# Sixteen-head local attention and eight experts on eight cores: a second weight quarter converted to bfloat16 in DRAM, and conversions by column halves

## The chip, the cores and the metric

The program runs on the eight cores of one Trainium2 chip, as two dies of four. Every core works on its own batch element, 2048 tokens of width 1024, with its own copy of all weights in device memory, and exchanges nothing with the others. The time is that of the slowest core in device microseconds; the runs of before gave a median of 1391.97 us (1390.81 to 1398.81, three runs).

## The reference

```python
xn = layernorm(x)                                  # (8, 2048, 1024)
# attention: 16 heads of 64, windows of 256 queries, keys from 128 before to 128 behind the window
q, k, v = split(xn @ w_qkv.T + b_qkv)
attn = softmax(q @ k_window.T / 8) @ v_window
a = attn @ w_proj.T + b_proj
# eight experts, the best two of each token
logits = xn @ gate_w.T + gate_b
top_v, top_i = top_k(logits, 2)
act_e = (xn @ w0[e].T + b0[e]) * silu(xn @ w1[e].T + b1[e])   # 1024 -> 2048
y_e = act_e @ w2[e].T + b2[e]                                 # 2048 -> 1024
out = x + a + sum(softmax(top_v) * y_top_i)
```

## The kernel before

The kernel has an attention stage and an expert stage. In the attention stage `build_order` writes out one order of work for all engines. There are 64 attention units, one for each window w and head pair p (u = 8w + p): `S` computes scores, ScalarE takes their exponential, `AV` multiplies with the values, and VectorE divides. Other work is put between the units by the lists `fill[u]`: queries and keys (`QK`), values (`V`), normalisation (`LN`) and transposition (`XT`) of later tiles of 128 tokens, routing (`RT3`), and the output projection `PROJ(ti, h)` of token tile ti, column half h. A projection takes a PSUM bank; VectorE adds it (L963) to a buffer `ob` which holds the residual x of the tile. There are four such buffers, used in the order of `OBI`. SP stores a finished tile to `out`, waits until the store has landed, and only then loads the residual of the buffer's next tile (L1144 to L1152). SP works through the same order, so the stores of normalised rows to `xn_scratch` (L1125), which the experts gather later, stand in the same queue. ScalarE's normalisation of tile 14 or 15 waits for the store of the tile two before.

All weights come as floats and are cast to bfloat16 by POOL's DMAs. The experts' matrices are cut in quarters n = 0 to 3: `wa0` to `wa3` (first matrices, a table of 8 x 128 rows of 8192) and `wb0` to `wb3` (second matrix, rows of 4096). Quarter `wa0` is converted once, in DRAM: in the attention stage, at each fourth unit from u = 8 on (s_av 8 + 4e, e = 0 to 7), POOL issues one DMA for expert e from `wa0` to `wa0_bf` (L1176). At its end POOL loads the first expert's weights.

In the expert stage each core runs through 39 blocks of 128 rows, sorted by expert. A block takes four steps; step s multiplies with a quarter of the first matrices (L563) and, three steps later, of the second (L539). The quarters `sa0` and `sb1` lie in single buffers, the others in two. POOL issues indirect gathers (L1183) for each block; their index lists are such that rows move only where the expert changes, and all others skip. They go in the order `sa0`, `sb1`, `xr` (the rows of a coming block), `wa1`, `wb2`, the scatter of a finished block, `wa2`, `wb3`, `wa3`, `wb0`. `sa0` is gathered from the converted table, `sb1` from the float table.

Of the kernel before, what the change touches and what calls it, by code (L numbers as in the profile page):

```python
# [8 lines left out]
BF16 = mybir.dt.bfloat16  # L9
# [11 lines left out]
NE = 8  # L21
# [19 lines left out]
def build_order():  # L41
    o = [("LS", 0), ("NW", 0, 1), ("LN", 0), ("XT", 0), ("LS", 1), ("LS", 2), ("NW", 1, 2), ("V", 0, 0)]
    o += [("LN", 1), ("LN", 2), ("XT", 1), ("XT", 2), ("LS", 3), ("LS", 4), ("NW", 3, 2), ("LN", 3), ("LN", 4)]
    o += [("V", 1, 0), ("V", 2, 0), ("LS", 5), ("LS", 6), ("V", 0, 1), ("V", 1, 1), ("LS", 7), ("NW", 5, 3)]
    o += [("V", 2, 1), ("XT", 3), ("XT", 4), ("LN", 5), ("LN", 6), ("V", 3, 0), ("V", 4, 0), ("V", 3, 1), ("V", 4, 1)]
    o += [("XT", 5), ("LN", 7), ("XT", 6), ("V", 5, 0), ("XT", 7), ("V", 6, 0), ("V", 5, 1), ("V", 6, 1)]
    o += [("V", 7, 0), ("V", 7, 1), ("GS",)]
    for p in range(NP):
        o += [("QK", 0, p, 0), ("QK", 0, p, 1)]
    fill = {u: [] for u in range(64)}  # L50
    for p in range(8):
        fill[p].append(("LG", p))
        if p:
            fill[p].append(("LT", p - 1))
    for i in range(4):
        fill[2 * i + 1] += [("QK", 1, i, 0), ("QK", 1, i, 1)]
        fill[i] += [("LS", 8 + i)] + ([("NW", 8, 4)] if i == 3 else [])
        fill[3 + i] += [("LN", 8 + i)]
        fill[4 + i] += [("XT", 8 + i)]
        fill[5 + i] += [("LS", 12 + i)]  # L60
    for i in range(4):
        fill[8 + i] += [("QK", 1, 4 + i, 0), ("QK", 1, 4 + i, 1)]
    fill[8] = [("LT", 7)] + fill[8] + [("NW", 12, 4), ("RT1",), ("V", 8, 0)]
    fill[9] += [("RT2",), ("V", 8, 1), ("V", 9, 0)]
    fill[10] += [("V", 9, 1), ("RK",), ("GW", 0)]
    fill[11] += [("GW", 1), ("GW", 2), ("GW", 3), ("V", 10, 0)]
    fill[12] += [("V", 10, 1), ("V", 11, 0)]
    fill[13] += [("V", 11, 1)]
    fill[14] += [("PROJ", 0, 0), ("PROJ", 0, 1)]
    fill[15] += [("PROJ", 1, 0), ("PROJ", 1, 1)]  # L70
    for p in range(8):
        fill[16 + p] += [("QK", 2, p, 0), ("QK", 2, p, 1)]
        fill[32 + p] += [("QK", 3, p, 0), ("QK", 3, p, 1)]
    for i in range(9):
        fill[16 + min(i, 7)] += [("RT3", i)]
    for i in range(4):
        fill[18 + i] += [("LN", 12 + i)]
        fill[19 + i] += [("XT", 12 + i)]
    for i in range(8):
        fill[24 + i] += [("V", 12 + i // 2, i % 2)]  # L80
    for w in (1, 2, 3, 4, 5, 6):
        for i in range(4):
            fill[8 * (w + 1) + 2 * i + 1] += [("PROJ", 2 * w + i // 2, i % 2)]
    fill[24] += [("OHB", 0)]
    fill[25] += [("OH", 0)]
    fill[26] += [("OHB", 1)]
    fill[28] += [("OH", 1)]
    fill[29] += [("OHB", 2)]
    fill[33] += [("OH", 2)]
    fill[34] += [("OHB", 3)]  # L90
    fill[36] += [("OH", 3)]
    fill[37] += [("TAB",)]
    fill[62] += [("BX",)]
    o += [("S", 0, 0), ("S", 0, 1)]
    for u in range(64):
        if u + 1 < 64:
            o += [("S", u + 1, 0), ("S", u + 1, 1)]
        o += fill[u]
        o.append(("AV", u))
    for i in range(4):  # L100
        o.append(("PROJ", 14 + i // 2, i % 2))
    return o
# [18 lines left out]
def build_program():  # L121
    nc = bass.Bass("TRN2", target_bir_lowering=False)
# [6 lines left out]
    wa0_in = nc.dram_tensor("wa0", [NE * 128, 8192], F32, kind="ExternalInput")  # L129
# [7 lines left out]
    out_hbm = nc.dram_tensor("out", [T + 128, D], F32, kind="ExternalOutput")  # L137
    xn_hbm = nc.dram_tensor("xn_scratch", [T, D], BF16)
    wa0b = nc.dram_tensor("wa0_bf", [NE * 128, 8192], BF16)

    stack = ExitStack()
    USABLE = 206 * KB
# [28 lines left out]
    idx_s = perm("idx_s", [128, NB], I32)  # L171
# [101 lines left out]
    def sem(name):  # L273
        return stack.enter_context(nc.semaphore(name))
# [13 lines left out]
    d_b2p = sem("d_b2p")  # L288
    d_wp = sem("d_wp")
    d_cv = sem("d_cv")  # L290
    d_a0 = sem("d_a0")
    d_b1 = sem("d_b1")
    d_a = [sem(f"d_a{i}") for i in (1, 2, 3)]
# [868 lines left out]
    def pool_program(g):  # L1162
# [8 lines left out]
        g.wait_ge(s_g, GUSE[("LG", 7)] + 1)  # L1171
        g.dma_start(out=wp[:], in_=wp_in[:]).then_inc(d_wp, 16)

        for e in range(NE):
            g.wait_ge(s_av, 8 + 4 * e)
            g.dma_start(out=wa0b[e * 128:(e + 1) * 128, :], in_=wa0_in[e * 128:(e + 1) * 128, :]).then_inc(d_cv, 16)  # L1176

        last_w = g.to_reg(NE * 128 - 1)
        last_t = g.to_reg(T - 1)
# [2 lines left out]
        def rows(out, table, idx, b, sm):  # L1182
            g.indirect_dma_start(out=out, out_offset=None, in_=table[:],  # L1183
                                 in_offset=bass.IndirectOffsetOnAxis(ap=idx[:, b:b + 1], axis=0),
                                 bounds_check=last_w, oob_is_err=False).then_inc(sm, 16)
# [27 lines left out]
            g.wait_ge(s_av, u)  # L1213
            g.dma_start(out=wbd[0][i], in_=wb_in[i][0:128, :]).then_inc(d_b[i], 16)
        g.wait_ge(s_av, 53)
        g.wait_ge(d_cv, 16 * NE)
        g.dma_start(out=sa0[:], in_=wa0b[0:128, :]).then_inc(d_a0, 16)
        g.wait_ge(s_g, len(GEV))
        g.wait_ge(d_o[2], OBN[2])
        g.wait_ge(d_o[3], OBN[3])  # L1220
        g.dma_start(out=sb1[:], in_=wb1_in[0:128, :]).then_inc(d_b1, 16)
        g.wait_ge(s_ao, 64)
        for b in range(NB):
            s0, s1 = b % 2, (b + 1) % 2
            if b + 1 < NB:
                g.wait_ge(s_h0, 4 * b + 1)
                rows(sa0[:], wa0b, idx_s, b, d_a0)
            if b:
                g.wait_ge(s_y, 4 * b - 2)
                rows(sb1[:], wb1_in, idx_s, b - 1, d_b1)  # L1230
            if b + 3 < NB:
                if b:
                    g.wait_ge(s_x, b)
                else:
                    g.wait_ge(s_ga, GCNT[GUSE[("BX",)]])
                gather(b + 3)
            if b + 1 < NB:
                g.wait_ge(s_h0, 4 * b + 2)
                rows(wad[s1][0], wa_in[0], idx_k[(1, 0)], b, d_a[0])
            if b:  # L1240
                g.wait_ge(s_y, 4 * b - 1)
                rows(wbd[s1][2], wb_in[2], idx_k[(0, 0)], b - 1, d_b[2])
            if b >= 2:
                if b == 2:
                    for i in range(4):
                        g.wait_ge(d_o[i], OBN[i])
                scatter(b - 2)
            if b + 1 < NB:
                g.wait_ge(s_h0, 4 * b + 3)
                rows(wad[s0][1], wa_in[1], idx_k[(0, 2)], b, d_a[1])  # L1250
            if b:
                g.wait_ge(s_y, 4 * b)
                rows(wbd[s0][3], wb_in[3], idx_k[(1, 0)], b - 1, d_b[3])
            if b + 1 < NB:
                g.wait_ge(s_h0, 4 * b + 4)
                rows(wad[s0][2], wa_in[2], idx_k[(0, 0)], b, d_a[2])
                g.wait_ge(s_y, 4 * b + 1)
                rows(wbd[s1][0], wb_in[0], idx_k[(1, 1)], b, d_b[0])
# [83 lines left out]
```

## Time and profile before

| | us |
|---|---|
| median of the runs (three) | 1391.97 |
| the profiled execution | 1387.32 |
| its span, slowest core (core 6) | 1385.8 |
| fastest core (core 5) | 1356.3 |
| TensorE busy on core 6 | 1265.0, 91% |
| DMA queue of POOL | 156.67 MB, 63.3% of 16 engines' span |
| DMA queue of SP | 38.98 MB, 8.7% |

The profiled execution is one run of the program, read on its slowest core unless another core is named. A row of waits says which engine waited at which line, for what, how long in total, how often and how long at most. A timeline row begins with start and duration in us; brackets give the idle time before it and what ended it. A DMA row gives packets, megabytes and the share of 16 engines' time in the stretch, or for an issue the count and the median time from issue to landing. Landing times contain the time that a transfer spends behind others.

### The profile page before, as it was taken

How to read it: one execution, taken by the hardware profiler on the slowest of the kernel's cores; microseconds unless marked ns; L12 is line 12 of the kernel's file. 1: busy time of each engine (PE TensorE's matmuls, PEld its weight loads, DVE VectorE, ACT ScalarE, POOL GpSimd, SP SyncE). 2: the span in 40 equal slices, each digit the busy share in tenths (PEclk: the TensorE clock that was granted, in tenths of full speed). 3: DMA queues.
4: the chain of work that ended last, by engine and by line, in shares of the span. 5: the costliest groups of instructions: out<-in, count | busy, mean ns of one | idle time of the engine just before them, and what ended most of it. 6: DMA issues, size and time to landing. Idle time of an engine off the chain costs nothing.

```text
span 1385.8 us, 27555 instructions; the slowest of 8 cores (1356.3 to 1385.8 us)
## 1 busy us (share of the span) xinstructions
PE 1265.0 (91%) x7530; PEld 615.3 (44%) x7530; DVE 699.2 (50%) x3290; ACT 458.4 (33%) x624; POOL 417.2 (30%) x410
## 2 busy tenths in 40 slices
PE   2899897879988799999998999999999999999996
PEld 1444443434444344444443444444444444444442
DVE  4416664778677554444443444444444444444441
ACT  2323333534455223323232232332232332323232
POOL 1000000000010034544453444454444454444432
PEclk9999999899999999999999999999999999999998
DMA  9925778567679768868866877999988977952122
GB/s 219 185 102 181 184 92 113 136 149 138 140 153 192 233 114 151 180 127 140 141 139 111 158 160 124 171 210 153 198 159 135 159 151 141 213 103 39 26 31 46
DMA packets 66280, 197.42 MB, mean 142 GB/s; under 512 B 39447, under 2 KB 39575, under 8 KB 55520
## 3 DMA queue, kind: packets, MB, share of 16 engines
q0 software_dynamic: 55344, 156.67, 63.3%
q1 hardware_dynamic: 10800, 38.98, 8.7%
q8 instruction: 79, 1.29, 0.4%
q14 instruction: 57, 0.47, 0.1%
HBM read 986.67 MB, written 49.81 MB: 748 GB/s over the span
## 4 chain that ended last, share of the span: by engine, by line
PE 69%; DMA 20%; DVE 5%; issue 2%; DVEq 2%; ACT 1%; SPq 0%; POOL 0%; ACTq 0%; POOLq 0%
PE ps L563 33%; PE psav L539 16%; DMA wex<-wa,idx_k 9%; PE psg L402 5%; DMA out<-ob 5%; DMA ob<-x 2%; PE psg L454 2%; PE psg L550 2%; PE psg L410 2%; DMA wex<-wb,idx_k 2%; PE psg L386 2%; DMA xs<-x 1%; PE ps L386 1%; DVEq L971 1%; DVE rc L970 1%
## 5 line engine op out<-in xcount | busy, mean ns | idle before, releaser
L563 PE MATMUL ps<-wex,xTb 128*128 x1872 | 427.3, 382 | 14.9 <-DMA wex<-wa,idx_k 14.9
L989 DVE STREAM_SHUFFLE ps<-cb 128x128 f32<-128x128 f32 x1248 | 285.5, 291 | 3.9 <-issue 1.1
L563 PEld LDWEIGHTS ps<-wex,xTb 128*128 128x128 bf16 x1872 | 179.6, 98 | 212.2 <-issue 21.8
L989 DVE LOAD_MASK_SELECT ps<-cb x1248 | 17.4, 14 | 452.9 <-ACT sil L1092 436.4
L539 PE MATMUL psav<-wex,acT 128*128 x936 | 222.5, 381 | 2.4 <-DMA wex<-wb,idx_k 2.4
L1065 ACT ACTIVATE acT<-psg 128x512 bf16<-128x512 bf16 x156 | 92.9, 595 | 362.8 <-PE psg L550 362.8
L1183 POOL DMA_INDIRECT wex<-wa,idx_k x114 | 114.1, 1001 | 217.3 <-PE ps L563 202.5
L1052 ACT ACTIVATE exp<-ps,c_shift 128x1024 bf16<-128x1024 f32 (+1 forms) x128 | 128.7, 1057 | 120.0 <-PE ps L480 119.4
L1092 ACT ACTIVATE sil<-ps 128x512 bf16<-128x512 f32 x156 | 93.1, 597 | 183.5 <-PE ps L563 182.2
L1183 POOL DMA_INDIRECT wex<-wb,idx_k x114 | 113.0, 991 | 105.1 <-PE psav L539 97.5
L563 PE MATMUL ps<-sa,xTb 128*128 128x512 bf16 x624 | 141.0, 379 | 1.4 <-DVE ps L989 1.4
L539 PEld LDWEIGHTS psav<-wex,acT 128*128 128x128 bf16 x936 | 90.4, 98 | 104.9 <-issue 4.3
L402 PE MATMUL psg<-xnT,wqk 128*128 128x512 bf16 x512 | 118.4, 386 | 17.1 <-DVE ob L963 11.8
L970 DVE RECIPROCAL rc<-psav 128x256 f32<-128x256 f32 x64 | 112.3, 1754 | 18.0 <-PE psav L508 17.1
L1011 DVE TENSOR_TENSOR act<-ps,sil 128x512 bf16<-128x512 f32 x156 | 107.7, 690 | 24.6 <-PE ps L563 10.4
L563 PEld LDWEIGHTS ps<-sa,xTb 128*128 128x128 bf16 x624 | 59.4, 98 | 66.0 <-issue 1.6
L402 PEld LDWEIGHTS psg<-xnT,wqk 128*128 128x128 bf16 x512 | 48.6, 99 | 78.7 <-issue 26.5
L539 PE MATMUL psav<-sb,acT 128*128 128x512 bf16 x312 | 73.7, 379 | 0.0
L1183 POOL DMA_INDIRECT sa<-wa_bf,idx_s x38 | 37.6, 990 | 106.0 <-PE ps L563 102.3
L1196 POOL DMA_INDIRECT out<-yb,tok_s x39 | 62.5, 1602 | 20.6 <-issue 11.3
L1176 POOL DMA_DIRECT2D wa_bf<-wa x8 | 4.0, 502 | 207.0 <-PE psav L508 207.0
L550 PEld LDWEIGHTS psg<-id_bf,act 128*128 128x128 bf16 x624 | 48.0, 98 | 39.9 <-issue 3.8
(199 smaller groups left out, 1086.3 us busy)
## 6 DMA issues: line engine op xcount, KB each, us to landing
wa_bf<-wa POOLq DMA_DIRECT2D x8, 2048.0 KB, 19.3
xs<-x SPq DMA_DIRECT2D x16, 512.0 KB, 6.4
xTc<-xTc SPq DMA_DIRECT2D x8, 1024.0 KB, 5.9
ob<-x SPq DMA_DIRECT2D x16, 512.0 KB, 7.0
out<-ob SPq DMA_DIRECT2D x16, 512.0 KB, 7.5
wex<-wa POOLq DMA_DIRECT2D x3, 2048.0 KB, 21.5
xn_scratch<-xnr SPq DMA_DIRECT2D x16, 256.0 KB, 8.3
wqk<-wqk POOLq DMA_DIRECT2D x4, 1024.0 KB, 26.6
```

Source lines behind the costliest of these rows:

```text
L402: m = t.matmul(ps[:], wqk[p][:, o:o + 128], xnT[c % 2][:, k * 512:(k + 1) * 512], start=k == 0, stop=k == 7)
L539: m = t.matmul(psav[h][:], acT[s % 3][:, j * 128:(j + 1) * 128], rhs, start=nn == 0 and j == 0, stop=nn == 3 and j == 3)
L550: m = t.transpose(psg[0][:].bitcast(BF16)[:, j * 128:(j + 1) * 128], act[s % 2][:, j * 128:(j + 1) * 128], id_bf[:])
L563: m = t.matmul(dst, xTb[b % 2][:, k * 128:(k + 1) * 128], rhs, start=False, stop=k == 7, skip_group_check=True)
L970: v.reciprocal(rc[u % 2][:], psav[u % 2][:, 256:512])
L989: m = v.stream_shuffle(bank[:, q * 128:(q + 1) * 128], cb[b % 2][:], [lane] * 32)
L1011: v.tensor_tensor(act[s % 2][:], ph0[s % 2], sil[s % 2][:], ALU.mult).then_inc(s_act, 1)
L1052: s.activation(out=e3, in_=p3, func=AF.Exp, bias=c_shift[:], scale=1.0 / 8.0).then_inc(s_exp, 1)
L1065: s.activation(out=acT[q % 3][:], in_=psg[0][:].bitcast(BF16)[:, 0:512], func=AF.Copy).then_inc(s_at, 1)
L1092: s.activation(out=sil[q % 2][:], in_=ph1[q % 2], func=AF.Silu).then_inc(s_sil, 1)
L1183: g.indirect_dma_start(out=out, out_offset=None, in_=table[:], in_offset=bass.IndirectOffsetOnAxis(ap=idx[:, b:b + 1], axis=0), bounds_che ...
L1196: g.indirect_dma_start(out=out_hbm[:], out_offset=bass.IndirectOffsetOnAxis(ap=tok_s[:, b:b + 1], axis=0), in_=yb[b % 2][:], in_offset=Non ...
```

## The change

The first quarter's conversion of each expert goes in two DMAs of 4096 columns in place of one of 8192. Behind them POOL converts the quarter `wb1` of the second matrix into a new table `wb1_bf`, in two DMAs of 2048 columns. The load of the first expert's `sb1` and all its gathers read the new table, and wait for all conversions. The first halves and second halves of the projections of tiles 2 and 3 move from units 17, 19, 21 and 23 to units 19, 20, 22 and 23; those of later windows stay.

```diff
     for w in (1, 2, 3, 4, 5, 6):
         for i in range(4):
-            fill[8 * (w + 1) + 2 * i + 1] += [("PROJ", 2 * w + i // 2, i % 2)]
+            o_ = (3, 4, 6, 7)[i] if w == 1 else 2 * i + 1
+            fill[8 * (w + 1) + o_] += [("PROJ", 2 * w + i // 2, i % 2)]
...
+    wb1b = nc.dram_tensor("wb1_bf", [NE * 128, 4096], BF16)
...
+        def narrow(table, w, e, c, n):
+            return g.dma_start(out=table[e * 128:(e + 1) * 128, c:c + n], in_=w[e * 128:(e + 1) * 128, c:c + n])
+
         for e in range(NE):
             g.wait_ge(s_av, 8 + 4 * e)
-            g.dma_start(out=wa0b[e * 128:(e + 1) * 128, :], in_=wa0_in[e * 128:(e + 1) * 128, :]).then_inc(d_cv, 16)
+            for c in range(2):
+                narrow(wa0b, wa0_in, e, c * 4096, 4096).then_inc(d_cv, 16)
+            for c in range(2):
+                narrow(wb1b, wb1_in, e, c * 2048, 2048).then_inc(d_cv1, 16)
...
-        g.wait_ge(d_cv, 16 * NE)
+        g.wait_ge(d_cv, 2 * 16 * NE)
...
-        g.dma_start(out=sb1[:], in_=wb1_in[0:128, :]).then_inc(d_b1, 16)
+        g.wait_ge(d_cv1, 2 * 16 * NE)
+        g.dma_start(out=sb1[:], in_=wb1b[0:128, :]).then_inc(d_b1, 16)
...
-                rows(sb1[:], wb1_in, idx_s, b - 1, d_b1)
+                rows(sb1[:], wb1b, idx_s, b - 1, d_b1)
```

## Rows read from the trace of the kernel before

**Rows 1.** Span and mean granted clock of each core.

```profile
core 0: 1372.3 us, clock 0.984
...
core 3: 1385.5 us, clock 0.979
core 4: 1375.9 us, clock 0.984
...
core 6: 1385.8 us, clock 0.979
```

**Rows 2.** Waits on core 6: us in total, times, longest.

```profile
DVE ob L963 <- DMA ob<-x: 18.5, 2, 14.2
PE ps L563 <- DMA wex<-wa,idx_k: 14.9, 7, 5.4
```

**Rows 3.** Waits of VectorE on core 3, 200 to 485 us.

```profile
DVE ob L963 <- DMA ob<-x: 12.5, 1, 12.5
```

**Rows 4.** Timeline of core 6, SP's load, then POOL's conversions e=2 and e=3.

```profile
222.32 0.33 SPq L1111 DMA_DIRECT2D ob<-x  x1
...
220.12 0.50 POOL L1176 DMA_DIRECT2D wa_bf<-wa  x1 [19.63 <-PE psav L508]
260.12 0.50 POOL L1176 DMA_DIRECT2D wa_bf<-wa  x1 [39.50 <-PE psav L508]
```

**Rows 5.** Timeline of core 0, the same conversions, and VectorE's additions of projections.

```profile
215.98 0.50 POOL L1176 DMA_DIRECT2D wa_bf<-wa  x1 [19.63 <-PE psav L508]
242.64 0.50 POOL L1176 DMA_DIRECT2D wa_bf<-wa  x1 [26.16 <-PE psav L508]
...
226.91 0.69 DVE L963 TENSOR_TENSOR ob<-ob,psg 128x512 f32<-128x512 f32 x1 [0.34 <-PE psg L454]
241.23 0.69 DVE L963 TENSOR_TENSOR ob<-ob,psg 128x512 f32<-128x512 f32 x1 [1.08 <-PE psg L454]
257.89 0.69 DVE L963 TENSOR_TENSOR ob<-ob,psg 128x512 f32<-128x512 f32 x1 [0.21 <-issue]
```

**Rows 6.** DMA queues, core 6: 198 to 214, 222 to 233, 439 to 457 us.

```profile
q0 software_dynamic: 48, 1.57, 78.7%
...
q1 hardware_dynamic: 5, 0.02, 2.4%
...
q0 software_dynamic: 408, 3.01, 85.5%
q1 hardware_dynamic: 267, 0.96, 14.8%
```

**Rows 7.** Core 3: TensorE's waits from 484 us, then all DMA packets, 708.5 to 709.5.

```profile
PE psav L539 <- DMA wex<-wb,idx_k: 10.5, 6, 3.1
PE ps L563 <- DMA wex<-wa,idx_k: 7.2, 8, 1.9
...
DMA packets 0, 0.00 MB, mean 0 GB/s; under 512 B 0, under 2 KB 0, under 8 KB 0
```

**Rows 8.** Timeline of TensorE on core 6, a projection and a late weight gather.

```profile
229.05 1.90 PE L454 MATMUL psg<-wp,aot 128*128 128x512 bf16 x8
...
741.16 1.44 PE L563 MATMUL ps<-wex,xTb 128*128 x3 [5.39 <-DMA wex<-wa,idx_k]
```

**Rows 9.** Line 1176, the conversions: core 6 (two rows), then core 4's landing.

```profile
L1176 POOL DMA_DIRECT2D wa_bf<-wa x8: 498/498/522, 159.9 to 365.5; - x8
DMA to landing us min/median/max: 15.0/19.3/29.8
...
DMA to landing us min/median/max: 17.3/21.2/28.5
```

**Rows 10.** DMA queue of POOL, core 6: 601.7 to 607.3, then 1199.2 to 1205.3 us.

```profile
q0 software_dynamic: 126, 1.03, 101.9%
...
q0 software_dynamic: 471, 2.32, 95.3%
```

**Rows 11.** TensorE's waits on core 4, from 484 us.

```profile
PE ps L563 <- DMA wex<-wa,idx_k: 17.2, 13, 3.3
```

More of the change, by code:

```diff
@@ L290, in build_program @@
     d_cv = sem("d_cv")
+    d_cv1 = sem("d_cv1")
     d_a0 = sem("d_a0")
```

## The prediction

> **What bounds the kernel now.** I began with the span of each core, because the metric is the slowest of eight. Cores 6 and 3 stand together at the top; core 4 is ten microseconds below core 6, core 0 thirteen [rows 1]. The question is what the slow ones do that the others don't.
>
> The waits of core 6 answer it. Its VectorE waited 18.5 us in two pieces for the load `ob<-x`, the longest 14.2 us [rows 2], at L963, which adds a projection to the residual; TensorE then waits for VectorE to free its bank. Core 3 has the same, 12.5 us in one piece [rows 3]. The timeline of core 6 shows what was late: the third conversion (e=2) was issued by POOL at 220.12, and the residual load for tile 2 followed on SP at 222.32, two microseconds too late to go first [rows 4]. VectorE stood at the projection of tile 2 (unit 17 of the order) until it landed. From that conversion to the next, four units on, core 6 took 260.12 - 220.12 = 40.0 us; core 0, which had issued its load ahead of the conversion, took 242.64 - 215.98 = 26.66 us [rows 4, 5]. The stall is thus worth 13.3 us on core 6, and on core 3, by its shorter wait (12.5 for 14.2), about 11.6. It isn't made up later: the spans of the two cores lie 13.5 us apart at the end [rows 1].
>
> Why a 512 KB load takes 22 us: the conversion before it (e=1) moves alone and consists of 48 packets of 32 KB in a 16 us window at 78.7% of 16 engines, 4.2 us for one packet. In the 11 us after the residual load was issued, only 5 packets of SP's queue moved [rows 6]. Where POOL moves packets of 7.4 KB (408 packets, 3.01 MB, 18 us) SP moved 267 beside them: nearly two for three, each engine one SP packet per 1.08 us (18 x 16 / 267) [rows 6]. The two queues take turns packet by packet, so the length of POOL's packet sets SP's pace.
>
> In the expert stage TensorE is fed nearly without a break, and what is left are waits for gathered weights: 14.9 us on core 6 for `wa` [rows 2], 10.5 for `wb` and 7.2 for `wa` on core 3 [rows 7].
>
> **The change, part by part.**
>
> *Column halves.* A half of a first-matrix quarter has rows of 4096 floats, so its bfloat16 packet is 8 KB in place of 32 KB, near the 7.4 KB of the row above; a half of the second-matrix quarter gives 4 KB. A 512 KB transfer of SP is 128 packets, 8 per engine: 8 x 1.08 = 8.6 us plus about 2 to start, so the load issued at 222.32 lands near 233 and not near 245. Gain: the stall, 11.6 on core 3 and 13.3 on core 6.
>
> *Projection later.* On core 0 the projections of unit 17 and of unit 19 reach VectorE at 226.91 and 241.23 [rows 5], so two units are 14.3 us, 12 without the projection's own work. Even a load that came no sooner would find most of its 14.2 us covered. Either of the two edits nearly suffices, so I count the stall once. The price: tile 3's first half goes from unit 21 to 22. In unit 21 VectorE is the busy one (its add at 257.89 follows other work with only 0.21 us idle [rows 5]) and the projection's matmuls are hidden; in unit 22 they may not be. A projection half's eight main matmuls take 1.90 us [rows 8]. Between 0 and 2.2 with its bias matmul; I take 1.5. SP passes the normalised-row stores of tiles 12 and 13 as before, and now tile 14's too, ahead of tile 2's store; ScalarE's normalisation of tiles 14 and 15 waits for the stores of 12 and 13, and behind ScalarE stand the exponentials. With load and store each 8.6 us in one ring, those stores land some 5 us later than now. TensorE has queries and keys of the next unit to go on with: between 0 and 6, I take 0.5. POOL issues 32 instructions for 8 at 0.5 us each; it sat idle between them, so nothing.
>
> *More conversion.* Each round reads 6 MB for 4 and writes 3 for 2. On core 6 the rounds run from 159.9 to 365.5, 29.4 us apart; the median landing on core 4, whose neighbour runs nearly in step, is 21.2 us [rows 9]. Less about 2 us of start, times 1.5, is 28.8: it just fits, if all cores are in step once the stall is gone. The last round then ends near 395, where the experts' first loads queue up behind it on POOL. The tail of attention already has a VectorE wait for a residual of 18.5 - 14.2 = 4.3 us [rows 2] while these loads run; pushing them back by up to 5 us leaves more of SP's traffic beside their long packets. Between 0 and 3; I take 1.5. Four DMAs a round for one cost no more in the queue: in the stretch with the 7.4 KB packets, which spans several loads of 1 MB, POOL's 85.5% and SP's 14.8% fill the engines without a gap [rows 6]. The Trainium skill ("DMA: Bandwidth & Descriptors", Anatomy of one DMA) speaks against cutting: a DMA has a fixed cost of about 2 us. By that, three more a round would be an estimated 6 us, the rounds wouldn't fit, and the time would be rival (c)'s; by the row the sum stands.
>
> *Second quarter of the second matrix as bfloat16 in the expert stage.* Gathering one expert's `sb1` from floats took 126 packets and 1.03 MB in a full 5.6 us window, 184 GB/s; in the window where the already converted `sa0` runs, the queue moves 2.32 MB in 6.1 us, 380 GB/s [rows 10]. So the gather shrinks by half, 2.8 us alone and some 4 beside others. It helps where the next gather stands right behind it: core 6 waited 5.39 us at 741.16 for such a `wa` [rows 8], of which some 4 should go. On core 3 it helps little. After its gather of `sb1` at the second change of expert the queue ran empty (no packet from 708.5 to 709.5 [rows 7]), and the waits that follow belong to gathers issued later. Between 0 and its 17.7; I take 1 for core 3, 4 or more for core 6. SP, VectorE and the matmuls see the same bytes in SBUF, so nothing else changes.
>
> **The sum.** Core 3: 1385.5 - 11.6 - 1 + 1.5 + 0.5 + 1.5 = 1376.4. Core 6: 1385.8 - 13.3 - 4 + 3.5 = 1372. Core 4, which had no stall but as long a chain of weights waits (17.2 us on `wa` [rows 11]): 1375.9 + 3.5 = 1379.4 less what it gains among these, 4 to 8, so 1371 to 1375. The slowest is then core 3, 9.4 below the slowest now. The profiled execution took 1387.3 with a span of 1385.8; it becomes 1377.9. The median of the runs is 4.7 above the profiled execution, and I keep that: 1391.97 - 9.4 = 1382.6, so 1382, -0.7%.
>
> **The rivals.** (a) *More than forecast*: the halved gather also thins the traffic of the neighbouring core, and core 3's 17.7 us of waits shrink too. By half, with no new cost: 1392 - 11.6 - 9 = 1371. For it: landings of one and the same conversion range from 15.0 to 29.8 us on core 6 [rows 9], so transfers do share something. Against: core 3's empty queue.
>
> (b) *Given back in attention*: the stall goes, but the stores that release ScalarE's normalisations, now beside a queue that is hardly ever empty, come 6 us late on every core and the tail costs 3: 1392 - 11.6 - 1 + 1.5 + 6 + 3 = 1390, no change. For it: the two stores go down the ring behind a load and another store. Against: before, they took as long behind 32 KB packets and nothing waited.
>
> (c) *Slower: the conversion runs over.* If a round takes 1.5 x 21.2 = 31.8 us, the seven later ones fall 2.4 us each further behind, 17 in all, and the last ends near 414. Then the experts' weights and every residual transfer of the tail are 20 us late; the tail's 4.3 us wait grows by 20 x (1 - 1.08/1.94), about 9 us, where 1.94 is my estimate of one turn beside packets of 16 KB (the 1.08 above, with a packet 0.6 to 0.9 us longer), and of the weights' own lateness, between 0 and 20, I leave 5, because they are loaded well ahead of the first block: 1382.6 + 14 = 1397. It decides once a round is longer than 29.4 us. For it: cores 4 and 6 landed a conversion in 21.2 us in step with the neighbour and 19.3 out of step [rows 9]. Against: 2 us for a neighbour is little. The Trainium skill ("HBM Reference", Access) says that the two cores of a domain share its bandwidth, which speaks against the change, as all cores convert at the same time. By the page's 358 GB/s for a core the round's 9.4 MB would be an estimated 26 us.
>
> (d) *The load is still late*, because turns aren't taken so: then the move alone leaves 14.2 - 12 = 2 us of stall, 1384. It differs too little to be told apart by time, and I count it with the forecast.
>
> **How the numbers follow.** The forecast (1378 to 1387, with (d)) 0.50; (a), 1366 to 1378, 0.27; (b), 1387 to 1394, 0.14; (c), above 1394, 0.09. About 1% (14 us) is what a measurement of this kernel can tell from no change. Below 1378 is (a) with a little of the forecast: 0.33. Above 1406 only the far part of (c): 0.06, which leaves 0.61 between. The range from 1369 to 1394 leaves out the bottom of (a) and (c), under 2 in 10.
>
> **What would show it.** Right, if in the new profile VectorE's wait for `ob<-x` near 230 us is gone on every core, the distance between rounds e=2 and e=3 is 27 to 29 us everywhere, and the spans of the cores lie closer. The residual load beside a conversion should land within about 12 us. In the expert stage `wa` gathers behind a real `sb1` should land 3 to 4 us sooner. I am wrong if ScalarE shows a wait for the stores at L1026, if the first expert load of POOL lands later than now relative to its issue by over 10 us, or if core 3's weights waits go the way of core 6's.

## The result, and the profile after it

The changed kernel takes 1434.07 us against 1391.39 us for the kernel before, a ratio of 1.0285 [1.0229, 1.0342]: slower by some 2.9%, where 0.7% faster was forecast and the range ended at 1394. The profiled execution took 1434.85 us. Some executions run slower throughout with a lower granted clock on one die; every ratio here leaves them out. No core is spared, and the order of the cores is another [rows 1]:

```profile
core 3: 1410.9 us, clock 0.968
...
core 6: 1426.0 us, clock 0.961
core 7: 1433.3 us, clock 0.965
```

The first question is in which stage the time went. The first matmul on `sa` begins the expert stage. The grouped timeline of core 6 gives its first and last start, before and then after:

```profile
L563 PE MATMUL ps<-sa,xTb x624: 376/379/379, 484.9 to 1348.5; 128*128 128x512 bf16 x156
```

```profile
L566 PE MATMUL ps<-sa,xTb x624: 376/379/379, 525.0 to 1388.6; 128*128 128x512 bf16 x156
```

On core 6 the first of these matmuls starts 40.1 us later, and so does the last. The same row of all eight cores, averaged, gives 474.1 us for the entry before (465.5 to 484.9) and 528.0 after (524.9 to 531.4). From the entry to the end of the span the mean was 900.7 us and is 891.9. So attention lost 53.8 us and the expert stage gave back 8.8. These two means (the "entry" and the "stage") are used for every kernel below; each comes from the one profiled execution of its kernel.

Now the place within attention. The waits of core 6 from 190 to 540 us (us in total, times, longest), which answer to [rows 2]:

```profile
DVE ob L966 <- DMA ob<-x: 38.5, 4, 20.5
...
ACT xnr L1029 <- DMA xn_scratch<-xnr: 32.1, 2, 30.7
```

and its timeline: the first transfer of conversion rounds e=2, 3 and 4 on POOL, then SyncE, then ScalarE's normalisations of tiles 13 and 14.

```profile
217.77 1.02 POOL L1178 DMA_DIRECT2D wa_bf<-wa  x2 [18.10 <-PE psav L511]
...
244.35 1.02 POOL L1178 DMA_DIRECT2D wa_bf<-wa  x2 [24.55 <-PE psav L511]
...
301.88 1.02 POOL L1178 DMA_DIRECT2D wa_bf<-wa  x2 [55.49 <-PE psav L511]
...
225.04 0.33 SPq L1114 DMA_DIRECT2D ob<-x  x1
225.47 0.52 SPq L1152 DMA_DIRECT2D out<-ob  x1
253.09 0.33 SPq L1114 DMA_DIRECT2D ob<-x  x1
253.54 28.46 SPq L1128 DMA_DIRECT2D xn_scratch<-xnr  x3
287.78 1.07 SPq L1114 DMA_DIRECT2D ob<-x  x2
...
240.03 1.23 ACT L1029 ACTIVATE xnr<-xs,nb,rs 128x1024 bf16<-128x1024 f32 x1
280.37 1.24 ACT L1029 ACTIVATE xnr<-xs,nb,rs 128x1024 bf16<-128x1024 f32 x1 [30.74 <-DMA xn_scratch<-xnr]
```

The timeline of core 6 before has its fifth round (e=4) here:

```profile
288.86 0.50 POOL L1176 DMA_DIRECT2D wa_bf<-wa  x1 [28.23 <-PE psav L508]
```

The stall that the forecast wanted to remove is gone, up to a rest of 3.6 us on core 6 and 7.1 us at most on the others. From e=2 to e=3 core 6 now takes 244.35 - 217.77 = 26.6 us, where it took 40.0 [rows 4]; on all cores it is 24.9 to 26.6. But from e=3 to e=4 it takes 57.5 us, where core 6 took 28.7 before. On the eight cores this distance is 57.5 to 62.2. The timeline says why. SyncE issued the out store of tile 1 at 225.47 and waited for it until 253.09, 27.6 us. Only then could it issue the store of tile 12's normalised rows (253.54), which took 26.8 us in its turn. ScalarE's normalisation of tile 14, which reuses that buffer, stood 30.74 us for it, and the exponentials stand behind it. On the other cores the longest such wait is 27.0 to 33.5 us.

Why a store of 512 KB takes 27.6 us is in the DMA queues of core 6, first 197 to 290 us before, then the same stretch after, and then 222 to 228 and 228 to 252 us after (packets, MB, share of 16 engines):

```profile
q0 software_dynamic: 240, 6.29, 51.1%
q1 hardware_dynamic: 1728, 5.24, 17.7%
```

```profile
q0 software_dynamic: 1728, 9.44, 86.9%
q1 hardware_dynamic: 1017, 2.93, 11.2%
...
q0 software_dynamic: 128, 0.62, 107.8%
q1 hardware_dynamic: 19, 0.02, 1.4%
...
q0 software_dynamic: 363, 2.23, 81.8%
q1 hardware_dynamic: 287, 1.05, 15.7%
```

Before, the two queues filled 69% of the engines, and SyncE had gaps between two rounds to itself. After, they fill 98%: three rounds follow one another from 197 to 290 us without a gap: (290 - 197.6)/3 = 31 us each. The residual load of tile 2 (225.04) and the out store of tile 1, issued half a microsecond apart, got no packet until 231 us, 6 us after the issue (the 19 small ones counted from 222 to 228 came before 225), and then one packet a turn on each engine. Each has 8 packets per engine and both stand in one ring, the load first: the load landed 18.6 us after its issue, the store 27.5 us after, and (27.5 - 6)/16 = 1.34 us is the turn.

What the gap had been worth is seen in the trace of before, where the same load and store were issued at 222.32 and 222.75. Beside the conversion e=2 SyncE's queue moved nothing for 10 us and 32 packets in the next 9; when the conversion was through, the other 250 went within 3 us (242.3 to 245.3).

The late part of attention lost as much. Core 6's distance from e=7 to the entry was 119.4 us and is 147.5. The chain that ended last, 402 to 530 us on core 6 (start, us, what):

```profile
402.20 27.42 DMA out<-ob
430.10 36.34 DMA out<-ob
466.92 24.03 DMA out<-ob
491.01 13.19 DMA ob<-x
```

SyncE waits for each out store before it may load into the same buffer, so these stores stand one behind the other and set the pace, 29 us a tile. They are the stores of tiles 7, 8 and 9. On the same core before, the first took 6.2 us (390.22 to 396.41) and the other two 27.1 and 21.3 us:

```profile
403.64 0.34 SPq L1149 DMA_DIRECT2D out<-ob  x1
430.72 0.33 SPq L1111 DMA_DIRECT2D ob<-x  x1
431.14 0.39 SPq L1149 DMA_DIRECT2D out<-ob  x1
452.40 0.33 SPq L1111 DMA_DIRECT2D ob<-x  x1
```

The conversions end much later: the last one of core 6 landed 15.6 us after its issue before, at 381 us, and 51.0 us after its issue now, near 429 us. The experts' first loads stand behind it in POOL's queue: they land 53.6 us after their issue, where it was 21.5. TensorE's clock fell with its idling: the stretch from 240 to 286 us had a granted clock of 0.69 with 19.92 us of work in 46, the same stretch before 0.88 with 37.55.

### The profile page after: what moved, and what is told of

It is laid out like the page before. It is cut to its first block, busy times and chain, and to the rows that moved or that the text cites. A ratio compares the mean times of both kernels' runs of the same rounds, so it can differ in the third digit from the quotient of the medians.

```text
span 1433.3 us, 27580 instructions; the slowest of 8 cores (1405.7 to 1433.3 us)
## 1 busy us (share of the span) xinstructions
PE 1268.9 (89%) x7530; PEld 617.0 (43%) x7530; DVE 699.4 (49%) x3290; ACT 458.6 (32%) x624; POOL 429.3 (30%) x434
## 4 chain that ended last, share of the span: by engine, by line
PE 58%; DMA 33%; DVE 4%; issue 2%; DVEq 1%; ACT 0%; SPq 0%; POOL 0%; POOLq 0%; ACTq 0%
PE ps L566 27%; DMA wex<-wa,idx_k 16%; PE psav L542 13%; DMA out<-ob 9%; PE psg L405 6%; DMA wex<-wb,idx_k 3%; PE psg L457 2%; DMA xn_scratch<-xnr 2%; PE psg L413 2%; PE psg L553 2%; PE psg L389 2%; DMA xs<-x 1%; PE ps L389 1%; PE psav L506 1%; PE ps L483 1%
## 5 line engine op out<-in xcount | busy, mean ns | idle before, releaser
L992 DVE LOAD_MASK_SELECT ps<-cb x1248 | 17.4, 14 | 455.5 <-ACT sil L1095 439.1
L506 PE MATMUL psav<-exp,vr 128*64 128x256 bf16 x480 | 60.4, 288 | 20.9 <-DVE aot L975 20.7
L1178 POOL DMA_DIRECT2D wa_bf<-wa x16 | 8.2, 518 | 213.7 <-PE psav L511 213.7
## 6 DMA issues: line engine op xcount, KB each, us to landing
ob<-x SPq DMA_DIRECT2D x16, 512.0 KB, 14.2
```

Of the source, the lines that this page charges most:

```text
L506: t.matmul(pa[r, 0:256], vr[kt % 12][:, p * 128 + hd * 64:p * 128 + hd * 64 + 64], e, start=fst, stop=lst, skip_group_check=True)
L992: m = v.stream_shuffle(bank[:, q * 128:(q + 1) * 128], cb[b % 2][:], [lane] * 32)
```

## The experiments

Every kernel was timed beside the kernel before on one chip. These chips differ by about 1%, and times in the expectations are on the scale of the first chip, so they are read by the ratio. t1 and t2 have only two executions each to compare, too few for an interval; the table has the quickest time and that of the kernel before. How far entry and stage can be trusted is seen in f1, which was measured twice: they differ by 2.6 and 1.7 us.

| kernel | ratio [95%] | entry, us | stage, us |
|---|---|---|---|
| before | | 474.1 | 900.7 |
| changed | 1.0285 [1.0229, 1.0342] | 528.0 | 891.9 |
| e1, move alone | 1.0037 [0.9974, 1.0101] | 479.9 | 899.5 |
| e2, changed without the move | 1.0378 [1.0335, 1.0421] | 534.3 | 896.1 |
| e3, move and halves, no wb1 | 1.0027 [0.9996, 1.0058] | 478.6 | 902.5 |
| e4, changed, by whole rows | 1.0625 [1.0588, 1.0662] | 569.3 | 890.8 |
| m1, changed, SyncE step later | 1.039 [1.0287, 1.0492] | 535.6 | 894.9 |
| m2, move, SyncE step later | 0.9962 [0.9921, 1.0003] | 476.4 | 904.6 |
| m3, changed, rounds spaced | 1.0363 [1.0262, 1.0464] | 549.3 | 892.1 |
| m4, changed, by quarters | 1.0239 [1.0156, 1.0322] | 529.1 | 894.8 |
| t1, half of wb1, float gather | 1431 to 1392 | 515.9 | 898.1 |
| t2, all of wb1, float gather | 1452 to 1392 | 532.3 | 903.7 |
| q1, wb1 in rounds 4 to 7, float gather | 1.0163 [1.0063, 1.0262] | 507.4 | 897.8 |
| q2, wb1 in rounds 0 to 3, float gather | 1.0128 [1.0038, 1.0217] | 501.2 | 904.6 |
| c1, e3 and SyncE step later | 1.0021 [0.9990, 1.0052] | 478.4 | 901.7 |
| f1, halves alone | 0.9956 [0.9914, 0.9998] | 473.6 | 906.5 |
| f1, a second time | 0.9956 [0.9912, 1.0000] | 476.2 | 904.8 |
| g1, quarters alone | 0.9987 [0.9952, 1.0022] | 478.8 | 907.2 |
| h1, later rounds | 1.0107 [1.0068, 1.0146] | 490.6 | 901.0 |
| h2, later rounds, halves | 1.0005 [0.9962, 1.0048] | 481.9 | 905.8 |

**Which part of the change.** Four kernels take it apart. e1 has only the edit of the order:

```diff
-            fill[8 * (w + 1) + 2 * i + 1] += [("PROJ", 2 * w + i // 2, i % 2)]
+            o_ = (3, 4, 6, 7)[i] if w == 1 else 2 * i + 1
+            fill[8 * (w + 1) + o_] += [("PROJ", 2 * w + i // 2, i % 2)]
```

> Only the projections of tiles 2 and 3 are two units later; the conversion is as before (wa0 alone, whole rows). Theory A (the bytes of the second table leave the conversion queue no gap, so that every transfer of SyncE shares the engines with it): the queue still empties between two rounds, xn stores land within some 10 us, ScalarE's layer norm of tiles 14 and 15 waits under 8 us, and the time is 1378 to 1394. Theory B (the move is to blame, because it puts the residual loads and the xn stores two units later into one another's way): the ScalarE wait is some 30 us here too and the time is 1415 or more.

e2 is the changed kernel with this edit undone.

> Conversions as in the changed kernel, projections of tiles 2 and 3 back at units 17, 19, 21 and 23. Theory A (bytes): the queue has no gap here either, out stores and xn stores of SyncE take 25 us and more from 200 to 300 us, and the time is 1420 to 1445, within 1% of the changed kernel. Theory B (move): the ScalarE wait goes and the time is 1380 to 1400.

e3 has the edit and the halves of wa0, nothing of wb1:

```diff
-            g.dma_start(out=wa0b[e * 128:(e + 1) * 128, :], in_=wa0_in[e * 128:(e + 1) * 128, :]).then_inc(d_cv, 16)
+            for c in range(2):
+                g.dma_start(out=wa0b[e * 128:(e + 1) * 128, c * 4096:(c + 1) * 4096],
+                            in_=wa0_in[e * 128:(e + 1) * 128, c * 4096:(c + 1) * 4096]).then_inc(d_cv, 16)
```

> Projections moved, wa0 converted by column halves, nothing of wb1 converted (sb1 gathered from floats as before). Theory A (bytes): 2 MB out a round as before, so a round is 20 us, the queue empties between rounds, and the time is 1375 to 1395. Theory C (the packets of a column half, 8 KB in place of 32 KB, are to blame, by their number in the queue): the rounds are as long as in the changed kernel and the time is 1415 or more.

e4 is the changed kernel with one transfer for each table and round:

```diff
-            for c in range(2):
-                narrow(wa0b, wa0_in, e, c * 4096, 4096).then_inc(d_cv, 16)
-            for c in range(2):
-                narrow(wb1b, wb1_in, e, c * 2048, 2048).then_inc(d_cv1, 16)
+            narrow(wa0b, wa0_in, e, 0, 8192).then_inc(d_cv, 16)
+            narrow(wb1b, wb1_in, e, 0, 4096).then_inc(d_cv1, 16)
```

> As the changed kernel, but both conversions by whole rows, one transfer each, with the 32 KB packets of the kernel before: the same bytes as the changed kernel, a quarter of the packets of the first table. Theory A (bytes): no gap in the queue either, and a turn is now some 4.8 us long instead of 1.2, so the time is 1425 to 1470. Theory C (small packets): 1375 to 1395.

Theory A holds in all four. Without the bytes of wb1 (e1, e3) the time is that of the kernel before; with them it is 3 to 6% longer, with the move or without it. Theories B and C fall: without the halves the loss is larger (e4 is 3.3% above the changed kernel), and without the move it isn't smaller (e2 is 0.9% above, with intervals that overlap). On the scale of the first chip e1 lies a little above its range (1397 us) and e4 above its own (1478 us). In e4, SyncE's timeline on core 0 shows what a longer packet does once the queue is full:

```profile
212.96 0.34 SPq L1152 DMA_DIRECT2D out<-ob  x1
253.82 0.33 SPq L1114 DMA_DIRECT2D ob<-x  x1
254.25 0.45 SPq L1152 DMA_DIRECT2D out<-ob  x1
292.60 0.33 SPq L1114 DMA_DIRECT2D ob<-x  x1
```

From the issue of an out store to the load that waits for it are 40.9 and 38.4 us, 27.6 in the changed kernel. The expectation for e1 missed one thing. Three of its eight cores show the ScalarE wait that it gave to theory B, at 17 to 18 us; this is core 6:

```profile
ACT xnr L1027 <- DMA xn_scratch<-xnr: 17.8, 1, 17.8
```

VectorE's wait for tile 2's residual had been 12.5 to 14.2 us on three cores; with the move alone it is gone but for 3.3 us on core 6, and ScalarE's wait for the xn store stands in its place. e2 shows the same exchange from the other side. Without the move ScalarE's wait is at most 0.4 us, and VectorE on core 6 waits twice as long as in the changed kernel:

```profile
DVE ob L965 <- DMA ob<-x: 78.8, 5, 35.8
```

The first of these waits is the one for tile 2's residual, which the change was made to remove:

```profile
243.96 0.69 DVE L965 TENSOR_TENSOR ob<-ob,psg 128x512 f32<-128x512 f32 x1 [15.68 <-DMA ob<-x]
```

On the eight cores of e2 it is 15.6 to 19.4 us, so beside the added bytes the halves didn't shorten it; in the changed kernel it is the move that took it away.

**Is it one wait?** m1 puts SyncE's wait for the out store of tile 1 behind the xn stores of tiles 12 and 13:

```diff
                 if 8 <= ti < 12:
                     load_x(ti + 4)
+                if ti == 13:
+                    q.wait_ge(d_o[1], obcount(1))
+                    load_res(3)
...
-                nt = [j for j in range(ti + 1, NT) if OBI[j] == OBI[ti]][:1]
+                nt = [j for j in range(ti + 1, NT) if OBI[j] == OBI[ti] and ti != 1][:1]
```

> The changed kernel, with one step of SyncE put elsewhere: its wait for the out store of tile 1 and the residual load of tile 3 that follows stand behind the xn stores of tiles 12 and 13 instead of ahead of them. Theory D (ScalarE's 27 to 33 us for the xn store of tile 12 is what the mid stall is made of, and SyncE's wait for the out store is half of it): the wait falls under 15 us and the time is 1405 to 1420. Theory A in its strong form (with the queue full every SyncE transfer takes 25 us or more, and the next one that somebody needs takes the place): VectorE's wait for the residual of tile 3 grows by what ScalarE's loses, and the time is 1425 to 1440.

m2 is e1 with the same edit.

> The kernel with the move alone (first series) plus the same step of SyncE put behind the xn stores; no change to the conversion. Where the move alone showed 17 us of ScalarE's wait on three of eight cores. Theory D: that wait is gone on every core, no core waits over 8 us, expert stages begin at 466 to 478 us on all cores, and the time is 0.6 to 1.2% under the kernel before. Theory A (strong): the wait goes to the residual load of tile 3, and the time is within 0.5% of the kernel before.

m1 gives the strong form of A in the main. ScalarE's wait falls to 7 to 12 us at the longest, VectorE's for the residuals rises from 38.5 to 75.3 us on core 6, and the time doesn't fall; it is a little above the range. Most of the rise isn't at tile 3, where it was expected, but later: up to 295 us core 6 has 9.8 us of these waits, 3.6 in the changed kernel. From the out store of tile 2 on, one chain of stores sets the end (core 7, the critical chain):

```profile
271.44 41.69 DMA out<-ob
314.30 31.05 DMA out<-ob
345.83 21.75 DMA out<-ob
368.07 24.36 DMA out<-ob
392.91 27.85 DMA out<-ob
```

With the queue full no single SyncE step is the cause: whichever transfer somebody needs next is late. In m2, whose queue has gaps, the same edit does remove the wait on all cores (entries 473.4 to 478.4). What is left there is the price of the move. On its core 7, POOL's rounds e=2, 3 and 4:

```profile
220.86 0.50 POOL L1180 DMA_DIRECT2D wa_bf<-wa  x1 [19.63 <-PE psav L509]
245.77 0.50 POOL L1180 DMA_DIRECT2D wa_bf<-wa  x1 [24.41 <-PE psav L509]
281.11 0.50 POOL L1180 DMA_DIRECT2D wa_bf<-wa  x1 [34.84 <-PE psav L509]
```

24.9 and 35.3 us, where a core without a stall took 26.7 and 28.7 before. From e=1 to e=7 these are 155.8 us for 151.9: the move, together with the later SyncE step, costs 3.9 us. All eight cores pay about this (154.2 to 156.2 us), the five without a stall too, and m2's interval reaches to no change. At the entry the distance is larger, 476.4 us for a mean of 467.9 on those five cores before; where the rest of it comes from isn't shown.

**Spacing and packet size.** m3 starts the eight rounds five units apart, from unit 1, in place of four apart, from unit 8. m4 cuts each half in two.

```diff
-            g.wait_ge(s_av, 8 + 4 * e)
+            g.wait_ge(s_av, 1 + 5 * e)
+            if e == 2:
+                g.wait_ge(s_g, GUSE[("LG", 7)] + 1)
+                g.dma_start(out=wp[:], in_=wp_in[:]).then_inc(d_wp, 16)
```

> The changed kernel with its eight rounds of conversion begun at units 1, 6, 11 and so on to 36, five units apart, instead of 8, 12 and so on to 36, four apart: the same transfers over 60 us more. Theory A (bytes against spacing): a round of 28 to 31 us then ends about when the next begins, some gaps come back, the waits of ScalarE and VectorE halve and the time is 1395 to 1422. If it is the residence of any conversion beside SyncE's transfers, not a full queue, that costs: 1428 to 1450.

```diff
-            for c in range(2):
-                narrow(wa0b, wa0_in, e, c * 4096, 4096).then_inc(d_cv, 16)
-            for c in range(2):
-                narrow(wb1b, wb1_in, e, c * 2048, 2048).then_inc(d_cv1, 16)
+            for c in range(4):
+                narrow(wa0b, wa0_in, e, c * 2048, 2048).then_inc(d_cv, 16)
+            for c in range(4):
+                narrow(wb1b, wb1_in, e, c * 1024, 1024).then_inc(d_cv1, 16)
```

> The changed kernel with both conversions by column quarters: packets of 4 and 2 KB instead of 8 and 4, the same bytes. With whole rows (32 KB packets) the time had been 1.0625 of the kernel before. Theory A with turns (SyncE's packets take turns with the queue's, so a shorter packet makes SyncE's transfers shorter although the queue stays full): transfers of 512 KB fall from 27 to 12 to 18 us and the time is 1400 to 1422. If the number of packets costs instead (a fixed time for each): rounds grow over 35 us and the time is 1440 or more.

m4 missed both its ranges, m3 that of its theory; m3's time (1442 us on the first scale) lies in the range of its rival, that any conversion beside SyncE's transfers costs, with or without a full queue. But m3 didn't get its gaps: on core 7 the queues filled 98 and 99% of the engines from 250 to 280 and from 280 to 310 us, and e1 and e3, where conversions run without this loss, speak against the rival. In m3 VectorE's waits fell (23.4 us on core 6 for 38.5), but the rounds that came earlier met other loads, SyncE's of `xTc` and x and POOL's own of the projection's weights `wp`, which the edit puts ahead of the third round. The critical chain of its core 7 shows them, and ScalarE there still waited 30.7 us:

```profile
108.47 19.16 DMA xTc<-xTc
133.57 14.07 DMA xTc<-xTc
165.05 29.35 DMA xs<-x
223.84 18.70 DMA wp<-wp
```

In m4 ScalarE's wait fell to 12 to 22 us and VectorE's rose to 50 to 66; its interval overlaps that of the changed kernel, so quarters can't be told from halves. With whole rows, halves and quarters at 1.0625, 1.0285 and 1.0239, the packet size matters most where packets are longest, and it doesn't make room.

**How many bytes, and where.** t2 is the changed kernel with `sb1` gathered from floats, t1 the same with only one of the two halves of wb1 converted, q1 and q2 the same with both halves in four of the eight rounds.

> Projections moved, wa0 by column halves, and of wb1 only the first column half converted in each round (512 KB more written a round instead of 1 MB); sb1 is gathered from floats, so that nothing reads the converted half: traffic alone. Without any of wb1 the time was 1.0027 of the kernel before, with both halves 1.0285. Threshold theory (nothing is lost until the queue stops emptying between rounds): a round is some 25 us, a little under the shortest spacing of 25 us to 29 us, and the ratio is 1.000 to 1.012. Proportional theory (each converted byte takes its share from SyncE's transfers): 1.013 to 1.022.

> The changed kernel with sb1 gathered from floats, so that the converted second matrix costs its traffic and brings nothing. Against the changed kernel it prices what the smaller gather gives back in the expert stage. If the gather gives 5 to 10 us, as the mean length of the expert stage suggests (892 us after, 901 before): ratio 1.032 to 1.040. If it gives nothing: 1.026 to 1.031.

> Traffic alone again (sb1 gathered from floats), with wb1 converted in rounds 4 to 7 only; rounds 0 to 3 convert wa0 alone. It prices the later part of attention. With no round of wb1 the ratio was 1.0027; with all eight, float gather, the two quiet times were 1452 and 1459 against about 1395, some 1.04. If the loss lies in the middle (ScalarE's 30 us for the xn store in rounds 1 and 2): ScalarE waits under 20 us, ratio 1.008 to 1.018. If in the late chain of out stores: 1.018 to 1.035.

> As the run before it, but wb1 converted in rounds 0 to 3 only. If the loss lies in the middle: ScalarE waits about 30 us, the late out stores take some 10 us each, the ratio is 1.015 to 1.03. If the loss lies late: 1.003 to 1.015. The two together should make some 1.04; less than the sum if a late SyncE chain has slack that an early stall uses up.

Against e3, which converts the same wa0 and nothing of wb1, the entry comes 37.3 us later with half the bytes and 53.7 with all. Both my theories for t1 fell: half the bytes cost 0.69 of the whole. Its rounds weren't the 25 us that I had expected: on core 6 three of them took from 199.8 to some 283 us, 28 us each, and the second and third were issued 20.1 and 24.9 us behind the one before. So the queue doesn't empty either; ScalarE's wait was 25 to 30 us. By place, the late rounds cost 28.8 us and the early ones 22.6, together 51.4 of the 53.7. The times of q1 and q2 fall into opposite theories, q1's into that of a loss in the middle, q2's into that of a late one: there are two losses, each in its own place, and they add. The early one is the xn store: ScalarE's longest wait is 27.5 to 32.6 us on all cores of q2, and in q1 three cores have one, of 3 to 21 us. The late one is the chain of out stores: VectorE waits 34 to 41 us for residuals in q1 and 5 to 14 us in q2. Here it is on core 3 of q1:

```profile
378.15 31.13 DMA out<-ob
409.76 35.61 DMA out<-ob
445.85 23.74 DMA out<-ob
469.65 13.85 DMA ob<-x
```

The gather from bfloat16 is worth what t2 has more in the expert stage than the changed kernel: 903.7 - 891.9 = 11.8 us. The pair is one of many: the stages of all kernels with the float gather lie between 897.8 and 907.2 us (mean 902.7), those with the bfloat16 gather between 890.8 and 896.1 us (mean 893.4), so some 9 us is the better figure.

**A version that beats both?** c1 is e3 with the SyncE step of m1. f1 is the kernel before with the halves of wa0 alone, g1 with quarters. h1 and h2 keep the projections where they were and start the rounds later, h1 by whole rows, h2 by halves:

```diff
-            g.wait_ge(s_av, 8 + 4 * e)
+            g.wait_ge(s_av, (8, 12, 18, 22, 26, 30, 33, 36)[e])
```

> No conversion of wb1: projections moved, wa0 by column halves, and SyncE's wait for the out store of tile 1 and the residual load of tile 3 behind the xn stores of tiles 12 and 13. The kernel with the move and this step of SyncE, conversion by whole rows, had 0.9962. If the shorter turn helps as long as the queue empties: no wait over 5 us for the residual or the xn stores, and 0.990 to 0.996. If halves bring nothing: 0.995 to 1.000.

> The kernel before with nothing changed but wa0 converted by column halves: projections where they were, wb1 from floats. My prediction's first step said that the residual load of tile 2 comes earlier by the shorter turn of a half. If so, VectorE's wait for it (12.5 to 14.2 us on three cores before) is under 6 us on all cores, and the ratio is 0.990 to 0.998. If the turn does not matter in this place: the wait is as before on some cores and the ratio is 0.998 to 1.005.

> The kernel before, with the start of conversion rounds 2 to 6 put later: after units 18, 22, 26, 30 and 33 instead of 16, 20, 24, 28 and 32; nothing else. Round 2 had been issued within some 6 us of the residual load of tile 2, and on three cores ahead of it. Theory (a SyncE transfer that is issued behind a round takes its turn with that round's packets, one issued ahead of it does not): VectorE's 12 to 14 us wait for this load goes on every core without the projections being moved, and the ratio is 0.988 to 0.996. Rival (the next SyncE transfers, the xn stores of tiles 12 and 13 and the load of tile 3, meet the later round instead): 0.997 to 1.006.

> The same later rounds with wa0 converted by column halves. Halves alone, rounds where they were, had given 0.9956. If later rounds and shorter turns add up: 0.985 to 0.993. If they cure the same wait: 0.993 to 0.998.

> The kernel before with wa0 converted by column quarters (4 KB packets), nothing else; wb1 from floats, projections where they were. By halves it had 0.9956 [0.9914, 0.9998]. If shorter turns go on helping while the queue empties between rounds: 0.988 to 0.996. If the 8 KB packets have given what there is, or the fourfold issues cost as much: 0.994 to 1.000.

> The halves alone once more, with more rounds, beside the quarters: 0.991 to 0.999 if the first measurement holds; 0.999 to 1.004 if it was chance.

f1 is the fastest version found, 0.9956 both times: 0.4%, hardly more than can be measured, and m2 at 0.9962 can't be told from it. Neither its entry (473.6 and 476.2 us for 474.1) nor its stage (906.5 and 904.8 us for 900.7) shows where the gain would lie. VectorE's wait for tile 2's residual shrinks by the shorter turn but isn't under 6 us everywhere, which I had expected: up to 9.5 us the first time and 11.2 the second. g1, at 0.9987, adds nothing, nor does c1, and h2, at 1.0005, missed both its ranges. h1 missed in an instructive way. VectorE's wait before 295 us is gone on all eight cores, as its theory says. But my list set the rounds e=5 and e=6 15 us apart, less than a round takes, and SyncE's out store at 325.81 waited 55.6 us behind them (core 3):

```profile
325.81 0.34 SPq L1149 DMA_DIRECT2D out<-ob  x1
381.37 0.33 SPq L1111 DMA_DIRECT2D ob<-x  x1
```

That is the changed kernel's fault in a kernel with no byte of wb1: two rounds closer than a round's length.

## Why the prediction was wrong

*The stall goes (gain 13.3 us on core 6).* The stall went, 26.6 us for 40.0, but not by both edits, each of which "nearly suffices". The move did it. By the halves the load was to land some 11 us after its issue; it took 17.4 to 18.9 us on the eight cores, and in e2, with the halves and without the move, the wait was longer than before. With the halves and no wb1 (f1) up to 11.2 us of it were left. And removing it brought nothing, even where nothing else was changed. In e1 the gain is paid back on three cores by ScalarE's wait for the xn store, which the forecast had named and set at "between 0 and 6, I take 0.5".

*That term is the one that failed*: it was 30.7 us on core 6 and 27.0 to 33.5 on the others. I let the stores come 5 us later, "with load and store each 8.6 us in one ring". Three things were wrong in that. The turn was 1.34 us for 1.08, a small error. SyncE's transfers began 5 to 7 us after their issue, where I had set 2; so load and store, one behind the other in the ring, landed after 18.6 and 27.5 us. And SyncE's program is serial, so the xn store wasn't even issued until the out store had landed, and then it stood behind tile 3's load in the same way: twice some 27 us in a row. A row that I used had the slow start in it: 5 packets in the 11 us after the load's issue [rows 6], where turns of 4.2 us would have given each of the 16 engines two.

*"It just fits."* A round was set at 28.8 us against a distance of 29.4, the mean over seven distances. That mean holds a first distance of 40.1 us. The next two are 20.1 and, without the stall, 26.6 us [rows 4, and core 6's e=1 at 199.99], the last two 21.0 and 26.8 us, and a round took 31. So the queue was full from the second round to 290 us and again from the fifth on, and the last round ended near 429 us, not near 395. The mean hid the two places where it couldn't fit, and those are the places where SyncE's chain was tight. t1 shows that 28 us a round didn't fit there either.

*The tail, "between 0 and 3".* It was 28 us on core 6 and 28.8 in q1. I had priced the weights' lateness and not the ring of four `ob` buffers, in which every tile's store is waited for before the buffer's next load: a tile has some 25 us (151.9 us for six without a stall), and the stores of tiles 7, 8 and 9 took 27.4, 36.3 and 24.0 us in a row, where they had taken 6.2, 27.1 and 21.3.

*The move, "between 0 and 2.2".* 3.9 us in m2, with the later SyncE step, and more than that in the four units after e=3 alone (35.3 for 28.7 us).

*Four transfers for one.* As I took it from the row, cutting cost nothing, as far as a cut in two shows it: e3 enters the expert stage 1.3 us before e1, less than the two measurements of f1 differ by. The Trainium skill ("DMA: Bandwidth & Descriptors", Anatomy of one DMA) has a fixed cost of about 2 us for each, which doesn't show here where others are under way behind it.

*The bfloat16 gather.* 11.8 us by t2 and some 9 by all kernels, where I took 1 for core 3 and 4 for core 6. Its spread I had wrong too, as far as one execution of each kernel shows it: core 6, the one with the example of [rows 8], gained nothing in its stage, core 3 gained 15.8 us. Its wait for `wa` is still there on core 6 (compare [rows 2]):

```profile
PE ps L566 <- DMA wex<-wa,idx_k: 11.8, 8, 3.8
```

*The rivals.* (b) and (c) were the right mechanisms, the xn stores that hold ScalarE and the round that runs over, and both came at once. I gave them 6 + 3 and 14 us, and chances of 0.14 and 0.09; the round of 31.8 us in (c) was nearer to the 31 measured than the forecast's. Rival (b) had against it that before "nothing waited" for these stores. That was so because the queue had just emptied when they were issued: core 6's out store took 23.4 us before, too, and the xn stores that followed it met no conversion.

What stays open: why SyncE's first packets take 5 to 7 us beside a full queue of 8 and 4 KB packets and some 10 us beside 32 KB packets; whether a round of 31 us is held up by the core's own engines or by the other cores, which convert at the same time (no run converts on one core alone); and what in f1, besides the shorter wait, makes its 0.4%.

## What to carry to other kernels

Before work is added to a background queue, compare its length with the shortest distance between two rounds, not with the mean: transfers of other engines are cheap as long as the background queue empties between rounds, and cost their whole length in turns when it doesn't. Then follow each foreground transfer through the program that issues it. Where an engine waits for one transfer before it issues the next, the slower transfer counts once for every step of that chain, and removing one wait passes it on to the next. Cutting a long conversion into column halves took most off the loss where the queue was full (1.0625 to 1.0285) and brought 0.4% at most where it wasn't; bytes that don't fit aren't made to fit by it.

## What was not expected of the hardware

Two queues served in turns, packet for packet, is what the forecast assumed, and the rows after come near to it (363 packets of POOL beside 287 of SyncE in 24 us, in the first 3 of which SyncE had none); the Trainium skill ("DMA: Bandwidth & Descriptors", Queues, rings and completion order) states the same round-robin between queue rows at the granularity of a packet. New was the start: beside the full queue SyncE's first packets came 5 to 7 us after the issue (cores 0, 5, 6 and 7), where with POOL's queue idle they came 2 to 3 us after it (core 6 of before, the load issued at 282.54). And half of the added bytes cost two thirds of the loss (37.3 of 53.7 us): here it mattered whether the queue emptied at the tight places, more than the share of bytes.
